# Half-tile packing, a bank of its own for the product, and four masks moved to VectorE in a masked graph-attention kernel

**Profile.** One profiled execution on the slowest core, in us unless ns is written; L12 is line 12 of the kernel. 1 busy time (PEld: TensorE's weight loads), 2 busy tenths in 40 slices (PEclk: granted clock), 3 DMA queues, 4 the chain that ended last, 5 costly groups with the idle time before them and its releaser, 6 DMA issues.

```text
span 175.6 us, 2328 instructions; the slowest of 8 cores (172.7 to 175.6 us)
## 1 busy us (share of the span) xinstructions
PE 108.5 (62%) x530; PEld 60.8 (35%) x530; DVE 110.3 (63%) x509; ACT 116.2 (66%) x175; POOL 100.1 (57%) x195
## 2 busy tenths in 40 slices
PE   0027751853969457395986537986917877498630
PEld 0011110221533232133542216554704745477420
DVE  0059969987976646885735378688485499416510
ACT  7046744997598696849899919999613744465520
POOL 8996003840704878787858850642787188853410
PEclk9999985599656966758579858699985899759995
DMA  5599999999999999999999999930110011000000
GB/s 172 172 312 320 338 338 334 338 336 328 343 322 347 327 331 317 331 324 320 336 328 336 307 328 349 321 155 6 40 39 9 6 35 46 7 20 21 11 22 26
DMA packets 7766, 38.20 MB, mean 217 GB/s; under 512 B 1647, under 2 KB 2842, under 8 KB 3524
## 3 DMA queue, kind: packets, MB, share of 16 engines
q1 hardware_dynamic: 6440, 35.81, 60.2%
q0 software_dynamic: 1248, 2.17, 5.7%
q10 hardware_dynamic: 60, 0.03, 0.1%
HBM read 37.82 MB, written 0.52 MB: 218 GB/s over the span
## 4 chain that ended last, share of the span: by engine, by line
DVE 23%; POOL 22%; PE 17%; DMA 13%; issue 12%; ACT 7%; SPq 1%; POOLq 0%; DVEq 0%; ACTq 0%
POOL work L616 15%; DMA work<-x,idx 9%; DMA a_sb<-a 4%; PE bank L1280 4%; PE bank L1196 3%; PE bank L1270 3%; POOL root L628 3%; PE bank L1293 2%; DVE edge_half L1055 2%; ACT work L714 2%; DVE V L845 2%; ACT mask_ring L691 2%; DVE top L875 2%; PE bank L1291 1%; DVE bn L964 1%
## 5 line engine op out<-in xcount | busy, mean ns | idle before, releaser
L691 ACT ACTIVATE mask_ring<-adj_ring,neg_half 127x2048 bf16<-127x2048 int32 (+1 forms) x33 | 65.5, 1994 | 18.3 <-DMA adj_ring<-adj 11.6
L616 POOL DMA_INDIRECT work<-x,idx x39 | 41.9, 1075 | 33.2 <-DVE idx L958 23.3
L1196 PE MATMUL bank<-mask_ring,pack_w 128*128 128x512 bf16 x128 | 47.3, 509 | 19.5 <-ACT mask_ring L691 14.3
L1196 PEld LDWEIGHTS bank<-mask_ring,pack_w 128*128 128x128 bf16 x128 | 13.1, 119 | 44.5 <-ACT mask_ring L691 21.7
L714 ACT ACTIVATE work<-work,shift,root 128x128 f32<-128x128 f32 x39 | 16.3, 481 | 11.9 <-POOL shift L630 11.9
L1270 PE MATMUL bank<-xT,w_z 128*128 128x384 f32 (+2 forms) x26 | 15.5, 687 | 8.6 <-ACT xT L723 8.0
L845 DVE MAX8 V<-bank 128x8 f32<-128x64 f32 (+2 forms) x72 | 15.5, 283 | 2.4 <-PE bank L1196 1.8
L964 DVE BATCH_NORM_STATS2 bn<-work 128x6 f32<-128x128 f32 x39 | 8.8, 281 | 12.2 <-DMA work<-x,idx 12.2
L1280 PE MATMUL bank<-diag,work 127*128 127x127 f32 (+2 forms) x78 | 14.2, 328 | 2.8 <-issue 2.7
L1280 PEld LDWEIGHTS bank<-diag,work 127*128 127x128 f32 x78 | 13.2, 243 | 5.1 <-issue 4.3
L976 DVE TENSOR_SCALAR_CACHE_REDUCE work<-bank,s_own 128x384 f32<-128x384 f32 (+2 forms) x13 | 7.9, 611 | 9.0 <-PE bank L1271 9.0
(11 more groups left out here) (162 smaller groups left out, 203.4 us busy)
## 6 DMA issues: line engine op xcount, KB each, us to landing
adj_ring<-adj SPq DMA_DIRECT2D x32, 1024.0 KB, 24.4
adj_ring<-adj_heavy SPq DMA_DIRECT2D x1, 1024.0 KB, 5.6
work<-x,idx POOLq DMA_INDIRECT x39, 7.0
x_own<-x_rows SPq DMA_DIRECT2D x1, 576.0 KB, 18.8
out<-x_own SPq DMA_DIRECT2D x7, 63.5 KB
mask_ring<-cell_no ACTq DMA_DIRECT2D x7, 4.0 KB
w_sb<-w SPq DMA_DIRECT2D x1, 64.0 KB, 5.1
wT<-work SPq DMA_DIRECT2D x4, 1.5 KB
```

The costliest lines, as they stand in the source:

```text
L616: pool.indirect_dma_start(out=G[:, e, :], out_offset=None, in_=x[:, :], in_offset=bass.IndirectOffsetOnAxis(ap=idx[:, e:e + 1], axis=0), b ...
L691: nc.scalar.activation(mask_ring[rows, q % RING, :], adj_ring[rows, q % RING, :], ACT.Sign, bias=neg_half[rows, 0:1]).then_inc(act_mask, 1)
L1196: last = nc.tensor.matmul(bank, pack_w[:, c * (QC // CELLS) + k, :] if t else heavy_w[:, k, :], of_bank(mask_ring[:, q % RING, k * CELLS:( ...
```

**Starting point.**

| what | value |
|---|---|
| median of 3 runs | 179.11 us (177.92 to 180.57) |
| the profiled execution's own time | 177.36 us |
| its span, slowest of 8 cores | 175.6 us (cores 172.7 to 175.6) |
| busy: TensorE matmul, VectorE, ScalarE, GpSimd | 108.5, 110.3, 116.2, 100.1 us |
| HBM read | 37.82 MB |
| ScalarE mask, one quarter | 1.99 us, 33 of them |
| TensorE packing matmuls, 128x512 | 128, 509 ns each |
| GpSimd gathers | 39 instructions, 1075 ns each |
| adjacency quarter from issue to landing, median | 24.4 us |

**Task.**

```python
def _L0_gnn_ref(input, W, a, adj, M):          # input: h, 8192 x 128; adj: 8192 x 8192 int32, sparse
    h = input @ W
    a_src = a[:OUT, 0]
    a_dst = a[OUT:, 0]
    e = jax.nn.leaky_relu((h[:M] @ a_src)[:, None] + (h @ a_dst)[None, :], negative_slope=ALPHA)   # 0.2
    valid = (adj[:M] > 0) & (h.sum(axis=1) != 0)[None, :]
    att = jax.nn.softmax(jnp.where(valid, e, NEG), axis=1)
    att = jnp.where(valid, att, 0.0)
    L = valid.sum(axis=1).astype(h.dtype)
    top = att.max(axis=1)
    attention = jnp.where(att >= THR, att, 0.0) * L[:, None]        # THR = 1e-4
    attention = jnp.where((top > THR)[:, None], attention, 0.0)
    h_prime = attention @ h
    return jax.nn.elu(h[:M] + h_prime)
h = jnp.maximum(_layernorm(x, axis=-1), 0.0)
x = x + _L0_gnn_ref(h, L0_gnn_W, L0_gnn_a, adj, 8192)
```

**Patch.**

- Tile 0's load is split so that the 1 x 32 + 8 x 8 = 96 wide partitions bring 1024 columns, not 2048; VectorE fills their other mask half with -1. The loads of W and a, and what is computed from them, come later.
- The adjacency columns are laid out anew, so that quarters 0 and 1 of a tile hold its first 512 cells and quarters 2 and 3 its last 512. A quarter is packed in 4 matmuls into one bank, and a half's keys can be taken after two quarters. Two banks serve the halves, not three; the bank that this frees is for the product with W, which shared a bank with the sums.
- The mask of quarter 1 of tiles 2, 4, 6 and 8 is made by VectorE as 0 or 2 (a constant in the 128th partition makes up for it).
- GpSimd no longer fills the gather buffer; VectorE does, from a small ramp. In the check for room two operations stand for 16, each gathered list has its own semaphore, the flag turn is in TensorE's order, and the order tables of all engines are new.

```diff
+WIDE = sum(rows * spread for rows, spread in SPREADS if spread > min(spread for _, spread in SPREADS))
...
-HALVES = 3
+HALVES = 2
 QUAD = 4
+
+BY_VECTOR = [(t, 1) for t in range(2, NTILE, 2)]
...
+VECTOR_ORDER = """keys 0, keys 1, decode 0, keys 2, consts 0, own 0, keys 3, decode 1, mask 2.1, bounds 0, rank 0,
+                  keys 4, weights 0, pick 0, keys 5, bounds 1, rank 1, pick 1, keys 6, pick 2, decode 2, pick 3, keys
+                  7, bounds 2, weights 1, mask 4.1, pick 4, stats 0, stats 1, keys 8, rank 2, stats 2, stats 3, pick
+                  5, keys 9, pick 6, decode 3, z 0, keys 10, bounds 3, stats 4, z 1, max 0, rank 3, rank 4, stats 5,
+                  keys 11, pick 7, z 2, stats 6, mask 6.1, pick 8, z 3, inv 0, keep 0, keys 12, z 4, max 1, keys 13,
+                  decode 4, z 5, bounds 4, stats 7, rank 5, rank 6, keys 14, pick 9, z 6, max 2, pick 10, stats 8, inv
...
+TENSOR_ORDER = """pack 0.0, pack 1.0, pack 1.1, pack 1.2, weights 0, pack 1.3, bounds 0, pack 2.0, pack 2.1, pack 2.2,
+                  lists 0, pack 2.3, bounds 1, pack 3.0, lists 1, pack 3.1, weights 1, lists 2, pack 3.2, lists 3,
+                  pack 3.3, bounds 2, pack 4.0, lists 4, own_turn 0, pack 4.1, own 0, pack 4.2, lists 5, pack 4.3,
+                  lists 6, turn 0, pack 5.0, turn 1, z 0, pack 5.1, bounds 3, turn 2, z 1, pack 5.2, pack 5.3, lists
...
         packed = banks[0:HALVES]
-        sought, xT_ps, z_ps, att_ps, summed = banks[HALVES:8]
+        sought, xT_ps, z_ps, att_ps, summed, product_ps = banks[HALVES:8]
         acc = summed[:, 0:P]
-        y_ps = summed[:, P:2 * P]
+        y_ps = product_ps[:, 0:P]
         L_COLS = MAX_CHUNK * (MAX_SLOTS + 1)
         lists_ps = sought[:, 0:L_COLS]
         bounds_ps = sought[:, L_COLS:L_COLS + 2 * NTILE].rearrange("p (b t) -> p b t", b=2)
         row_bounds_ps = sought[:, L_COLS + 2 * NTILE:L_COLS + 2 * NTILE + 3]
-        flag_ps = att_ps[0:1, 0:P]
+        FLAG_COL = L_COLS + 2 * NTILE + 4
+        flag_ps = sought[0:1, FLAG_COL:FLAG_COL + P]
...
         def wait_mask(eng, q):
-            eng.wait_ge(act_mask, q + 1)
+            by_vector = [quarter_no(t, c) for t, c in BY_VECTOR]
+            if q in by_vector:
+                eng.wait_ge(dve_mask, by_vector.index(q) + 1)
+            else:
+                eng.wait_ge(act_mask, q + 1 - sum(m < q for m in by_vector))
 
         def wait_adj(eng, q):
 
-            eng.wait_ge(adj_in[q % RING], 16 * (q // RING + 1))
+
+            eng.wait_ge(adj_in[q % RING], 16 * (q // RING + (2 if q % RING == 0 else 1)))
...
-            sp.dma_start(adj_ring[:, 0, :], adj_heavy).then_inc(adj_in[0], 16)
-            sp.dma_start(w_sb[:, :], w).then_inc(w_in, 16)
-            sp.dma_start(a_sb[:, 0:1], a[D:2 * D, :]).then_inc(w_in, 16)
-            sp.dma_start(a_sb[:, 2:3], a[0:D, :]).then_inc(w_in, 16)
+
+            sp.dma_start(adj_ring[WIDE:P, 0, :], adj_heavy[WIDE:P, :]).then_inc(adj_in[0], 16)
+            sp.dma_start(adj_ring[0:WIDE, 0, 0:CELLS], adj_heavy[0:WIDE, 0:CELLS]).then_inc(adj_in[0], 16)
...
+                    sp.dma_start(w_sb[:, :], w).then_inc(w_in, 16)
+                    sp.dma_start(a_sb[:, 0:1], a[D:2 * D, :]).then_inc(w_in, 16)
+                    sp.dma_start(a_sb[:, 2:3], a[0:D, :]).then_inc(w_in, 16)
...
-            sp.wait_ge(out_stored, 16 * NTILE)
             stand_apart(sp)
             with sp.If(count > 0):
-                sp.dma_start(f_x, x_nodes).then_inc(f_x_in, 16)
...
+            pool.iota(ramp, pattern=[[1, D]], base=0, channel_multiplier=0, allow_small_or_imprecise_dtypes=True).then_inc(ramp_ready, 1)
...
-            o.then(pool.iota(G[:, :, :], pattern=[[0, NLIST], [1, D]], base=0, channel_multiplier=0, allow_small_or_imprecise_dtypes=True))
...
+            def cell_rows(_):
+
+                act.wait_ge(pack_ready, PACK_CONSTS)
+                act.dma_start(mask_ring[SPARE:P, 1, :].rearrange("p (k c) -> p k c", c=BANK), cell_no[0:4, 0:BANK]).then_inc(cells_in, 16)
+                act.wait_ge(row_filled, ROW_CONSTS)
+                act.dma_start(pack_w[SPARE:P, :, :], cell_row[:, :, :]).then_inc(cells_in, 16)
+                by_vector = {quarter_no(t, c) % RING for t, c in BY_VECTOR}
+                for slot in (*range(2, RING), 0):
+                    half, second = divmod((slot - 1) % QUARTERS, 2)
+                    if slot == 0:
+
+                        act.wait_ge(packed_ready, 1)
+                    if second:
+                        act.dma_start(mask_ring[SPARE:P, slot, :], second_row[:, int(slot in by_vector), :]).then_inc(cells_in, 16)
+                    else:
+                        act.dma_start(mask_ring[SPARE:P, slot, :].rearrange("p (k c) -> p k c", c=BANK),
+                                      cell_no[0:4, half * BANK:(half + 1) * BANK]).then_inc(cells_in, 16)
 
             def make_mask(t, c):
                 q = quarter_no(t, c)
                 wait_adj(act, q)
-                rows = slice(0, SPARE if t else P)
+                if t == 0:
+                    nc.scalar.activation(mask_ring[:, 0, 0:CELLS], adj_ring[:, 0, 0:CELLS], ACT.Sign, bias=neg_half[:, 0:1])
+                    act.wait_ge(bare_ready, 1)
+                    nc.scalar.activation(mask_ring[WIDE:P, 0, CELLS:], adj_ring[WIDE:P, 0, CELLS:], ACT.Sign,
+                                         bias=neg_half[WIDE:P, 0:1]).then_inc(act_mask, 1)
+                    return
+                rows = slice(0, SPARE)
                 nc.scalar.activation(mask_ring[rows, q % RING, :], adj_ring[rows, q % RING, :], ACT.Sign,
                                      bias=neg_half[rows, 0:1]).then_inc(act_mask, 1)
...
+            def make_mask(t, c):
+                q = quarter_no(t, c)
+                wait_adj(dve, q)
+                rows = slice(0, SPARE)
+                nc.vector.tensor_scalar(mask_ring[rows, q % RING, :], adj_ring[rows, q % RING, :], 0, 2.0, ALU.is_gt, ALU.mult).then_inc(dve_mask, 1)
...
-                dve.wait_ge(packed_ready, quarter_no(t, QUARTERS - 1 if t else 0) + 1)
+                dve.wait_ge(packed_ready, quarter_no(t, 2 * bk + 1 if t else 0) + 1)
...
-                for n, tiles in enumerate(GROUPS):
-                    of = slice(tiles[0], tiles[-1] + 1)
-                    o.then(nc.vector.tensor_scalar(bad[:, 1, of], top[:, of, SLOTS[n] - 1], float(EXP_OFF), None, ALU.is_ge))
-                for t in range(NTILE):
-                    S = slots_of(t)
-                    o.then(nc.vector.tensor_tensor(bad[:, 2, t:t + 1], sides[:, t, 0, S:S + 1], degree[:, t:t + 1], ALU.add))
-                o.settle()
-                o.then(nc.vector.tensor_tensor(bad[:, 3, :], bad[:, 2, :], room[:, :], ALU.is_gt))
+                o.then(nc.vector.tensor_tensor(bad[:, 1, :], degree[:, :], room[:, 1, :], ALU.is_ge))
+                o.then(nc.vector.tensor_tensor(bad[:, 2, :], bounds[:, 0, :], degree[:, :], ALU.add))
+                o.settle()
...
-            nc.vector.tensor_tensor(row_upto[:, :], row_before[:, :], row_of[:, :], ALU.add).then_inc(tri_ready, 1)
-            dve.wait_ge(edges_ready, EDGE_CONSTS)
-            nc.vector.tensor_scalar(edge_half[:, :], edge_half[:, :], 0.5, None, ALU.add).then_inc(half_ready, 1)
+            dve.wait_ge(ramp_ready, 1)
+            nc.vector.tensor_copy(G[:, :, :], ramp.unsqueeze(1).to_broadcast([P, NLIST, D])).then_inc(G_filled, 1)
...
-                for bk in range(2):
+                    pe.wait_ge(cells_in, 16 * (RING + 1))
+                if t == 0:
+                    for bk in range(2):
+                        bank = packed[bk][:, :].rearrange("p (a c) -> p a c", a=2)
+                        nc.tensor.matmul(packed[bk][:, :], cell_w[:, :], cell_no[0:3, bk * BANK:(bk + 1) * BANK], start=True, stop=False)
+                        for k in range(HEAVY_COLS // CELLS):
+                            last = nc.tensor.matmul(bank, heavy_w[:, k, :], of_bank(mask_ring[:, 0, k * CELLS:(k + 1) * CELLS], bk),
+                                                    start=False, stop=(k == HEAVY_COLS // CELLS - 1))
+                else:
+
+                    bk, second = divmod(c, 2)
                     h = 2 * t + bk
-                    if c == 0 and h >= HALVES:
+                    if not second and h >= HALVES:
 
                         pe.wait_ge(keys_taken, h - HALVES + 1)
-                    bank = packed[h % HALVES][:, :].rearrange("p (a c) -> p a c", a=2)
-                    if t == 0:
-                        nc.tensor.matmul(bank, cell_w[:, :], of_bank(cell_no[:, :], bk), start=True, stop=False)
-                    for k in range(QC // CELLS):
-                        last = nc.tensor.matmul(bank, pack_w[:, c * (QC // CELLS) + k, :] if t else heavy_w[:, k, :],
-                                                of_bank(mask_ring[:, q % RING, k * CELLS:(k + 1) * CELLS], bk),
-                                                start=(t > 0 and c == 0 and k == 0),
```

(75 more changed lines are left out.)

117 lines of the change are left out of this document (75 added, 42 removed).

**Effect.** Faster: a run takes 5.3% less time than it did.

The changed kernel took 169.59 us (168.72 to 170.39), the kernel before 178.94 us in the same runs: a ratio of 0.947 with a 95% interval of 0.938 to 0.955, or 9.4 us less. In some executions the cores of one die run at a lower granted clock and the time is longer; every ratio leaves them out, and where they would shift a run's time, the times of the others are given.

The account below looks back on a forecast made before the run. Transfers were taken to set the pace up to about 115 us, then the last masks and a tail of some 55 us. The terms summed to about 6 us, from 179.1 to 173; predicted 173.3 us, between 168.5 and 178.

Parts of the forecast that it names:

- sums that no longer wait: In the tail, sums no longer wait for the ELU's read of their bank: about 0.6 us for some three tiles, 1.8 us.
- a mask less for ScalarE in tile 8: While the last quarters arrive, ScalarE, then full, gives away a mask of 2.00 us in tile 8: 1 to 2 us saved.
- VectorE's masks at 2 to 3 us each: Cost set against the gain: VectorE gets four masks, estimated at 2 to 3 us each, with less room from 110 to 120 us.
- the stream 1.2 us shorter: In the transfers, 96 x 4 KB aren't read: 0.39 MB at 328 GB/s, 1.2 us saved.
- the room check: On the chain to the end, 16 small operations of 1.55 us become two: about 1.3 us saved.
- a later wait for the stores: On the path to the end, waiting later for the stores gives perhaps 0.3 us.
- The other side: VectorE's masks delay keys, picks and gathers; the tail waits for gathers, time stays about 179.5 us; 26% within 2%, 6% slower.

**Why the prediction was right, and why it was too small.**

The direction was right, the shared bank was rightly named as one cause, and 169.59 us lies in the range of 168.5 to 178 us. The forecast of 173.3 us was a gain of 6 us where 9.4 us came. That the time fell within the range is owed to its width: the new orders had no term in the sum, though putting back the place of one or two lists alone costs 3 to 4.5 us.

**The main cause** is a PSUM bank of its own for the product together with orders that make use of it. Every engine works off its stages in a fixed order. While the product with W and the sums shared a bank, each tile's sums had to wait until the ELU had read the product of the tile ahead, and so did everything behind those sums on TensorE. With the product put back into that bank (and each product and ELU moved ahead of the next tile's sums, so that the engines can go on), the changed kernel took 183.89 us, and with the very same orders but the bank separate 169.51 us: 14.4 us, and TensorE's waits for the ELU's read alone were 16.7 us. Those orders weren't tuned for a shared bank, so the 14.4 us are what the bank is worth in the new orders and not a share of the 9.4 us. In the orders of the kernel before the same wait was 2.0 us in all, and giving that kernel the separate bank alone made no difference (ratio 1.005, 0.999 to 1.011). Nor do early lists gain anything alone: moved forward in the kernel before, they brought the last gather 6.3 us earlier and made the kernel 2.2% slower. It isn't decisive that the new orders put a tile's sums ahead of the last one's product: the run of 169.51 us had each product first. What the bank frees is the sums, which no longer wait for the ELU. The effects of single removals, 14.4 us for the bank, 2 to 3 us for the masks, about 3 us for the last list and 4.5 us for the lists of tiles 5 and 6, overlap and don't add up to 9.4 us.

**The Trainium skill on the bank.** The page "PSUM — Partial Sum Buffer", section "PSUM bank collisions raise a hardware error", says that two engines must not touch one bank and partition quadrant at once, even at different columns. By that rule TensorE's sums may not run while the ELU reads the product beside them, which is why the wait went with the shared bank. No run here shows a collision; obeying the rule cost TensorE waits of 16.7 us in the new orders and 2.0 us in the old.

**Step: sums that no longer wait, 0.6 us for three tiles, 1.8 us.** The right wait, priced in the wrong kernel. The prediction saved 0.6 us of the three short rows in front of one tile's sums (0.41 + 0.30 + 0.24 us), three times. That is about what the wait cost TensorE in the kernel before, 2.0 us, and removing it there gained nothing. What the term missed is that without the wait other orders become good. From the sums of tile 5 to those of tile 8, three steps, core 0 took 12.4 us before and 7.2 us after, 5.2 us less with everything of the change in place, though one of the three steps now holds a new wait for the small transfers of the flag check.

**Step: the orders.** The prediction didn't count them at all, though the new tables were in the diff. Placing only the last list late cost 2.9 to 3.6 us, only those of tiles 5 and 6 late 4.2 to 4.5 us. That was the largest omission.

**Step: a mask less for ScalarE in tile 8, 1 to 2 us.** Too narrow. All four masks given back to ScalarE cost 2.3 us by the times and 3.1 us by the ratios, and the last mask then ended 3.6 us later, more than the 1.99 us that one mask takes: not only the mask nearest the end counts. What tile 8's mask is worth alone no run shows.

**Step: VectorE's masks at 2 to 3 us each.** Too dear. The trace shows them at 1.22 us (1.41 us at most), where ScalarE takes 1.99 us for the same 127 x 2048 elements. By the Trainium skill's "VectorE: DVE Perf Modes", section "Mode 2×_2P — use both read ports for one tensor", a tensor_scalar on 4-byte data in SBUF gives two results per cycle; at the page's 0.96 GHz that is an estimate of 1.07 us for 2048 elements. The trace agrees: it shows 1.22 us, 0.15 us above the estimate.

**Step: the stream 1.2 us shorter.** 0.40 MB less was read, and the last mask ended 1.4 us sooner (122.3 against 123.7 us). But that needed the masks on VectorE too: with them back on ScalarE and everything else of the change in place, the last mask ended at 125.9 us, later than in the kernel before.

**Step: the room check, about 1.3 us.** It was on the chain before, 1.55 us for 16 operations, and isn't among the rows of the chain after, where the two operations take 0.23 us (137.26 to 137.49 us on VectorE). The size fits; that the time gains it is read from the traces and not tried.

**Step: a later wait for the stores, 0.3 us.** It went the other way: from the row that issues the last store to the end of the span the median core took 5.1 us before and 6.4 us after.

**The other side.** The way to no gain, VectorE's masks pushing picks and gathers back, didn't happen. The last lists of node numbers, of tiles 6, 7 and 8, came 12.2, 13.9 and 8.0 us earlier on core 0. A mask on VectorE did hold up TensorE once, for 13.0 us up to 41.95 us, but in a stretch where the transfers set the pace.

**What stays open** is how much of the rest is the half-tile layout's. Two attempts to give the kernel before the bank and a similar tail order, without that layout, took 187.9 and 185.2 us; so bank and orders need something else of the change, or better orders than those. In the second the packing matmuls waited 20.9 us for keys, against 11.6 us before, but with the bank alone they waited 17.7 us at no loss. From the last mask to the last tile decoded it took 9.0 us before, 7.1 us after, and 6.6 us with the masks back on ScalarE. Both point to half tiles, and neither shows it. The new beginning, VectorE's filling of the gather buffer and the shorter room check weren't run alone either.

**What to carry to other kernels.**

When two stages share a PSUM bank, don't price the wait by the short rows in front of one matmul: ask which orders the wait forbids on every in-order engine, since the bank gave nothing in the old orders, where the wait was 2.0 us, and the new orders lost 14.4 us without the bank. When a diff rewrites order tables, compare where the gathers and lists of the last third stand; moving the lists of one or two tiles cost 3 to 4.5 us. A part that is worth nothing, or harms, when it is added to the old kernel can still be needed by the new one, so test by taking away as well as by adding.

**What the runs showed that was not expected.**

- One small VectorE operation, adding 0.5 to 128 x 640 16-bit numbers, took 4.30 us in the kernel before while GpSimd filled the gather buffer (4.58 us), and 0.32 us in the changed kernel, with nothing on GpSimd beside it. Timeline rows of the kernel before, then of the one after:

```profile
11.62 4.58 POOL L596 IOTA work<- 128x4992 f32 x1
...
12.07 4.30 DVE L1055 TENSOR_SCALAR edge_half<-edge_half 128x640 f16<-128x640 f16 x1
```

```profile
27.02 0.32 DVE L1111 TENSOR_SCALAR edge_half<-edge_half 128x640 f16<-128x640 f16 x1
```

  The Trainium skill's "GPSIMD Engine Reference", section "Specifications", says that the two engines share their SBUF interfaces, with contention when VectorE runs in a two-port mode; the traces agree (4.30 us beside GpSimd, 0.32 us without it), though no run changed this alone.

- It may work the other way too. A gather's issue on GpSimd that overlaps VectorE's mask of 118.50 us took 1.72 us, where the median is 1.0 us; over the eight cores, issues beside a whole such mask took 1.38 to 1.87 us. But the kernel before, without masks on VectorE, has single issues of 1.58 and 1.69 us as well, and no run separates the two.

```profile
118.12 1.72 POOL L650 DMA_INDIRECT work<-x,idx  x1 [0.30 <-issue]
```

```profile
118.50 1.22 DVE L888 TENSOR_SCALAR mask_ring<-adj_ring 127x2048 bf16<-127x2048 int32 x1
```

- In the changed kernel TensorE stood idle for 13.0 us on end, waiting for VectorE to make its first mask, at 40.67 us. Between 30 and 40 us it ran no matmul at all, while the DMA engines were full (share 0.99). No run prices it. The wait, in us in total, times, longest:

```profile
PE bank L1271 <- DVE mask_ring L888: 13.0, 1, 13.0
```
